# Another order of turns, loads and fc tiles in the first stage of a gated attention and quantized-MLP block

## The chip, the cores and the metric

The kernel runs on the 8 NeuronCores of one Trainium2 chip, all with the same program: each core takes 4 of the 32 batches, and all have their own copy of the MLP's weights. The metric is the device time of the slowest core in microseconds. Lower is better. Engines: PE is TensorE (PEld its weight loads), DVE is VectorE, ACT is ScalarE, POOL is GpSimd, SP is the sync engine, which issues DMAs.

## The reference

Per batch, 256 tokens by 512 features. First a cross-attention-like part with a tanh gelu, then an MLP whose inputs and weights are rounded in blocks of 32 to a shared exponent and 3 mantissa bits:

```python
x = x + tanh(g_xattn[0]) * einsum('etf,efh->eth', gelu_tanh(einsum('eth,efh->etf', layernorm(x), ctx)), ctx)
h = gelu(block_quant(layernorm(x)) @ block_quant(w_fc).T + b_fc)     # 512 -> 2048, exact gelu
x = x + tanh(g_ffn[0]) * (block_quant(h) @ block_quant(w_proj).T + b_proj)   # 2048 -> 512

def block_quant(v):      # blocks of 32 along the summed dimension
    e = floor(log2(max(abs(block))))
    return round(v / 2**(e - 3)) * 2**(e - 3)
```

## The kernel before, in words

A core has 1024 tokens, as 8 token tiles of 128 (two to a batch, `b` = 0 to 3), in two groups of four tiles (`g` = 0, 1). The MLP's hidden width of 2048 is 16 tiles of 128. The kernel is written engine by engine: each engine has one list of steps, run strictly in the order written, and semaphores tie the lists together. A scheduler is not involved; what the change edits are these lists.

**First stage, per batch.** VectorE (`stats1`), GpSimd (`norm1`) and VectorE or, for batches 2 and 3, ScalarE (`norm1`) normalize the token tiles. TensorE turns them with a transpose (`turn("xn", n)`) into one of four PSUM banks of `ps_t`, and ScalarE copies them out in pairs (`copy("xn", n)`). `scores(b)` multiplies by the context's columns into `ps_h`, ScalarE applies the gelu (`gelu1(b)`), `mix(m)` multiplies by the context's rows into `ps_o`, and VectorE adds the result to `x` (`residual1(m)`). For the second layernorm there are `stats2(b)` on VectorE, and `norm2(b)` on GpSimd and ScalarE.

**Rounding of the MLP's input and fc weights.** ScalarE takes the weights' magnitudes (`magnitudes_fc(c)`, for five loads c of 2, 2, 4, 4, 4 tiles), VectorE their block maxima and exponents (`magic_fc(c)`), and `turn("fc", n)` turns a tile and adds and takes away a magic number times the power of two in the same PSUM bank, which rounds it. ScalarE's `copy("fc", n)` casts a pair into `fcT`. The same for the normalized x (`round_x(b)` on VectorE, `turn("xq", n)`, `copy("xq", n)` into `xqT`); batch 3 is rounded on VectorE and turned by DMA instead.

**MLP.** `fc(g, t)` is four matmuls of 512 columns (one group's tokens) for hidden tile t, `gelu(g, t)` on ScalarE puts the result into `hid`, `magnitudes_four(g, c)` or `magnitudes(g, n)` takes magnitudes into a ring of two `habs` buffers, VectorE's `hidden_max(g, c)` their maxima and `hidden_scales(g)` the powers of two. `round_hidden(g, n)` rounds slices of `hid` into `hq`. The proj weights are rounded by ScalarE's `magnitudes_proj(c)` and VectorE's `proj_scales`, `proj_int` and `proj_rounded`. `project(g, n)` and `finish(m)` multiply; ScalarE and GpSimd finish tiles 0 to 3, VectorE (`residual2(m)`) tiles 4 to 7, and the results are stored.

Three ties matter to the change. A turn waits until the copy of the last user of its bank is done. `fc(0, t)` has two banks and waits for gelu t - 2. `fc(1, 0)` waits for every copy, the last of which is `copy("xq", 4)`:

```python
if t == 0:
    pe.wait_ge(copied, TURN["xq", GT - 1] + 1 if g == 0 else len(TURNS))
```

The table `TURNS` lists the turns in order; `copied` and `turned` count through it. Loads are issued by SP in the order of its list and share one queue.

Of the kernel before, what the change touches and what calls it, by code (L numbers as in the profile page):

```python
# [51 lines left out]
TURNS = [("xn", 0, 1), ("xn", 1, 1), ("xn", 2, 2), ("xn", 4, 2), ("fc", 0, 2), ("fc", 2, 2), ("xn", 6, 2),  # L52
         ("xq", 0, 2), ("fc", 4, 2), ("xq", 2, 2), ("fc", 6, 2), ("fc", 8, 2), ("fc", 10, 2), ("fc", 12, 2),
# [13 lines left out]
def gated_block(nc, x_dram, cols_dram, rows_dram, g_xattn, g_ffn, fc_dram, b_fc, proj_dram, b_proj, out_dram):  # L67
    place = {}

    with ExitStack() as stack:  # L70
# [305 lines left out]
        def _(pe):  # L376
# [153 lines left out]
            mix(3)  # L530
            turn("fc", 2)
            turn("fc", 3)
            turn("xn", 6)
            turn("xn", 7)
# [60 lines left out]
        def _(act):  # L595
# [106 lines left out]
            gelu1(1)
# [1 line left out]
            copy("xn", 4)
# [1 line left out]
            norm1(3)
            copy("fc", 0)
            magnitudes_fc(2)
            copy("fc", 2)
# [2 lines left out]
            magnitudes_proj(0)
# [1 line left out]
            magnitudes_proj(1)
# [409 lines left out]
```

## Time and profile before

| | us |
|---|---|
| median of 3 runs (lowest to highest) | 126.69 (126.11 to 126.95) |
| profiled run, its own time | 126.27 |
| span of its slowest core (core 5) | 124.1 |
| spans of the eight cores | 121.9 to 124.1 |
| busy on core 5: PE / DVE / ACT / POOL | 114.7 / 102.5 / 81.6 / 22.7 |

The profiled run's time is 2.2 us longer than the span of its slowest core, which runs from the core's first instruction to its last. Busy times are of core 5; the engines run beside each other, so they don't add up to the span.

### The profile page before, as it was taken

How to read it: one execution, taken by the hardware profiler on the slowest of the kernel's cores; microseconds unless marked ns; L12 is line 12 of the kernel's file. 1: busy time of each engine (PE TensorE's matmuls, PEld its weight loads, DVE VectorE, ACT ScalarE, POOL GpSimd, SP SyncE). 2: the span in 40 equal slices, each digit the busy share in tenths (PEclk: the TensorE clock that was granted, in tenths of full speed). 3: DMA queues.
4: the chain of work that ended last, by engine and by line, in shares of the span. 5: the costliest groups of instructions: out<-in, count | busy, mean ns of one | idle time of the engine just before them, and what ended most of it. 6: DMA issues, size and time to landing. Idle time of an engine off the chain costs nothing.

```text
span 124.1 us, 1644 instructions; the slowest of 8 cores (121.9 to 124.1 us)
## 1 busy us (share of the span) xinstructions
PE 114.7 (92%) x576; PEld 68.1 (55%) x576; DVE 102.5 (83%) x170; ACT 81.6 (66%) x95; POOL 22.7 (18%) x48
## 2 busy tenths in 40 slices
PE   4999999999999999999999975999999799999960
PEld 4989757666877864446636533444444244444420
DVE  1534458839984999999999999999999999999980
ACT  4421228699979999999999998689999105300000
POOL 2222042330300000052810000091042000460000
PEclk9999999999999999999999999999999999999999
DMA  2989999999999998200079016649929990099533
GB/s 66 269 236 304 316 297 311 357 325 333 338 315 319 337 359 277 75 3 0 0 141 195 7 23 183 217 80 194 203 41 137 184 181 3 2 116 155 149 114 143
DMA packets 8972, 22.65 MB, mean 183 GB/s; under 512 B 1924, under 2 KB 2436, under 8 KB 8068
## 3 DMA queue, kind: packets, MB, share of 16 engines
q1 hardware_dynamic: 6128, 17.31, 43.0%
q0 software_dynamic: 2832, 5.24, 26.4%
q8 instruction: 4, 0.07, 0.2%
q14 instruction: 4, 0.03, 0.1%
q10 hardware_dynamic: 4, 0.00, 0.0%
HBM read 14.95 MB, written 3.15 MB: 146 GB/s over the span
## 4 chain that ended last, share of the span: by engine, by line
DVE 59%; PE 23%; issue 8%; ACT 3%; DMA 3%; POOL 1%; POOLq 0%
DVE hq L991 13%; PE ps_h L419 9%; DVE projT L925 6%; DVE hq L999 5%; DVE projT L887 4%; PE ps_t L391 4%; PE ps_o L437 4%; DVE habs L944 3%; DVE xmax L816 3%; DVE fcT L864 3%; DVE hmax L947 3%; DMA x<-x_dram 3%; DVE x L1011 2%; DVE x L789 2%; PE ps_t L405 2%
## 5 line engine op out<-in xcount | busy, mean ns | idle before, releaser
L457 PE MATMUL ps_h<-xqT,fcT 128*128 128x512 bf16 x96 | 22.9, 379 | 2.2 <-ACT xqT L608 1.2
L457 PEld LDWEIGHTS ps_h<-xqT,fcT 128*128 128x128 bf16 x96 | 9.1, 98 | 15.0 <-issue 2.0
L642 ACT ACTIVATE hid<-ps_h,fc_bias 128x512 f32<-128x512 f32 x24 | 15.9, 688 | 1.7 <-PE ps_h L457 1.7
L991 DVE TENSOR_TENSOR hq<-hid,hinv 128x1024 int16<-128x1024 f32 (+3 forms) x13 | 16.9, 1300 | 0.0
L419 PE MATMUL ps_h<-norm,ctx 128*128 128x256 f32 x64 | 14.7, 383 | 0.2 <-ACT norm L608 0.2
L473 PE MATMUL ps_t<-projT,hq 128*128 128x512 bf16 x64 | 14.6, 379 | 0.0
L419 PEld LDWEIGHTS ps_h<-norm,ctx 128*128 128x128 f32 x64 | 12.0, 192 | 2.7 <-ACT norm L608 1.1
L437 PE MATMUL ps_o<-ctx,act 128*128 128x512 f32 x28 | 13.1, 596 | 0.0
L669 ACT ACTIVATE habs<-hid 128x2048 bf16<-128x2048 bf16 x6 | 11.5, 1909 | 0.2
L864 DVE TENSOR_TENSOR fcT<-fcT 128x512 bf16<-128x512 bf16 (+5 forms) x25 | 8.1, 323 | 3.3 <-ACT fcT L675 2.6
L473 PEld LDWEIGHTS ps_t<-projT,hq 128*128 128x128 bf16 x64 | 6.3, 98 | 7.5
L775 DVE BATCH_NORM_STATS2 bn<-x 128x6 f32<-128x512 f32 x8 | 5.2, 688 | 6.1 <-DMA x<-x_dram 6.0
L405 PEld LDWEIGHTS ps_t<-eye,fc_raw 128*128 128x128 f32 x64 | 8.0, 141 | 3.7 <-issue 1.0
L999 DVE TENSOR_TENSOR hq<-hq,hstep 128x1024 bf16<-128x1024 int16 (+3 forms) x13 | 9.5, 733 | 0.4
L405 PE MATMUL ps_t<-eye,fc_raw 128*128 128x128 f32 x64 | 9.6, 273 | 0.0
L503 PE MATMUL ps_o<-magic 128*128 128x128 bf16 x58 | 7.0, 313 | 1.8 <-DVE magic L1016 1.8
L473 PE MATMUL ps_o<-projT,hq 128*128 128x512 bf16 x32 | 7.6, 379 | 0.7 <-DVE hq L999 0.7
L608 ACT CAST fcT<-ps_t 128x1024 bf16<-128x1024 f32 x8 | 8.0, 1003 | 0.0
L608 ACT COPY norm<-ps_t 128x1024 f32<-128x1024 f32 (+1 forms) x5 | 4.2, 839 | 5.8 <-PE ps_t L391 5.8
L675 ACT ACTIVATE fcT<-fc_raw 128x2048 bf16<-128x2048 bf16 (+1 forms) x5 | 7.9, 1575 | 0.0
L437 PEld LDWEIGHTS ps_o<-ctx,act 128*128 128x128 f32 x28 | 5.2, 190 | 4.8 <-issue 4.3
L816 DVE TENSOR_REDUCE xmax<-x2n 128x32 f32<-128x1024 f32 x4 | 7.6, 1893 | 0.2 <-issue 0.2
(98 smaller groups left out, 193.7 us busy)
## 6 DMA issues: line engine op xcount, KB each, us to landing
fc_raw<-w_fc_dram SPq DMA_DIRECT2D x3, 1024.0 KB, 24.0
x<-x_dram SPq DMA_DIRECT2D x8, 256.0 KB, 9.1
ctx<-cols_dram SPq DMA_DIRECT2D x4, 512.0 KB, 14.7
ctx<-rows_dram SPq DMA_DIRECT2D x4, 512.0 KB, 19.0
proj_front<-w_proj_dram SPq DMA_DIRECT2D x2, 1024.0 KB, 21.9
proj_tail<-w_proj_dram SPq DMA_DIRECT2D x2, 1024.0 KB, 27.3
x<-y_bias POOLq DMA_DIRECT2D x2, 1024.0 KB, 9.6
out_dram<-x SPq DMA_DIRECT2D x8, 256.0 KB, 2.8
```

Of the source, the lines that this page charges most:

```text
L405: pe.matmul(whole[:, k, :], src[:, k * P:(k + 1) * P], eye[:], is_transpose=True, start=(k == 0), stop=False)
L419: mm = pe.matmul(scores_bank(b, c), cols[:, b, k, c * P:(c + 1) * P], xnT[:, b % RING, k, :], start=(k == 0), stop=(k == KT - 1))
L437: mm = pe.matmul(ps_o[:, m % MIX_RING, :], act1[:, b, c, m % MB * P:(m % MB + 1) * P], rows[:, b, c, :], start=(c == 0), stop=(c == FT - 1))
L457: mm = pe.matmul(hidden_bank(g, t), fcT[:, k, t * P:(t + 1) * P], xqT[:, k, TOK * g:TOK * (g + 1)], start=(k == 0), stop=(k == KT - 1))
L473: mm = pe.matmul(result_bank(GT * g + m), hq[g][:, t, m * P:(m + 1) * P], projT[:, t, :], start=(t == 0), stop=(t == HT - 1))
L608: nc.scalar.copy(dst.rearrange("p k (c n) -> p c k n", c=count), ps_t[:, bank:bank + count]).then_inc(copied, 1)
L642: nc.scalar.activation(hid[g][:, t, :], hidden_bank(g, t), ACT.Gelu, bias=fc_bias[:, t:t + 1]).then_inc(gelu_done, 1)
L669: nc.scalar.activation(habs[g][:, n % RING], upper(hid[g][:, HC * c:HC * (c + 1), :]), ACT.Abs).then_inc(habs_ready, 2)
L816: nc.vector.tensor_reduce(xmax[:].rearrange("p (m q) -> p m q", m=MB), src.rearrange("p m i q -> p m q i"), AX_X, ALU.max, apply_absolute_ ...
L864: nc.vector.tensor_tensor(low, low, high, ALU.max).then_inc(fcmax_done, 1)
L991: nc.vector.tensor_tensor(hq[g][:, at, tok].bitcast(I16), hid[g][:, at, tok], hinv[:, tok].unsqueeze(1).broadcast_to([P, end - t, tok.stop ...
L999: nc.vector.tensor_tensor(hq[g][:, at, tok], hq[g][:, at, tok].bitcast(I16), hstep[:, tok].unsqueeze(1).broadcast_to([P, end - t, tok.stop ...
```

## The change

The order of steps in the lists of SP, GpSimd, TensorE, ScalarE and VectorE is another one; no step is added, dropped or altered. In TensorE's list xn 6 and 7 are turned right behind `mix(3)`, and both xq pairs of the first group are turned, each behind a `scores`, ahead of fc 2 and 3 and the rest. Later turns of fc tiles stand one `fc(0, t)` or so earlier, the turns of xq 4 and 5 stand ahead of `fc(0, 14)`, and `fc(1, 15)` ahead of `project(0, 0)`. In SP's list x 6 and 7 go ahead of the fc weights, `fc(1)` and `fc(2)` behind proj loads.

```diff
-TURNS = [("xn", 0, 1), ("xn", 1, 1), ("xn", 2, 2), ("xn", 4, 2), ("fc", 0, 2), ("fc", 2, 2), ("xn", 6, 2),
-         ("xq", 0, 2), ("fc", 4, 2), ("xq", 2, 2), ("fc", 6, 2), ("fc", 8, 2), ("fc", 10, 2), ("fc", 12, 2),
+TURNS = [("xn", 0, 1), ("xn", 1, 1), ("xn", 2, 2), ("xn", 4, 2), ("xn", 6, 2), ("fc", 0, 2), ("xq", 0, 2),
+         ("xq", 2, 2), ("fc", 2, 2), ("fc", 4, 2), ("fc", 6, 2), ("fc", 8, 2), ("fc", 10, 2), ("fc", 12, 2),
...
@@ loads (SP) @@
             load_cols(1)
+            load_x(6)
+            load_x(7)
             load_fc(0)
             load_rows(1)
-            load_x(7)
-            load_x(6)
+            load_proj(0)
+            load_cols(2)
             load_fc(1)
-            load_fc(2)
-            load_cols(2)
-            load_proj(0)
             load_proj(1)
             load_cols(3)
+            load_fc(2)
+            load_fc_bias()
+            load_rows(2)
             load_fc(3)
-            load_rows(2)
-            load_fc_bias()
+            load_fc(4)
             load_proj(2)
-            load_fc(4)
...
@@ TensorE, end of the first stage @@
             fc(0, 8)
+            turn("fc", 12)
+            turn("fc", 13)
             fc(0, 9)
             fc(0, 10)
-            turn("fc", 12)
-            turn("fc", 13)
-            fc(0, 11)
             turn("fc", 14)
             turn("fc", 15)
-            for n in range(12, 16):
-                fc(0, n)
+            fc(0, 11)
+            fc(0, 12)
+            fc(0, 13)
             turn("xq", 4)
             turn("xq", 5)
...
@@ ScalarE, early @@
             norm1(2)
+            gelu1(1)
             magnitudes_fc(0)
-            gelu1(1)
+            norm1(3)
+            copy("xn", 4)
...
@@ VectorE @@
+            stats1(4)
             stats2(0)
+            residual1(2)
             magic_fc(0)
-            stats1(4)
-            magic_fc(1)
-            residual1(2)
...
+            hidden_max(0, 1)
             hidden_max(0, 2)
+            proj_int(3)
             hidden_max(0, 3)
             hidden_scales(0)
             hidden_magic()
-            proj_int(3)
```

What stands in the queues shows it at three places. TensorE at the end of the first stage, before: the four-matmul groups into `ps_h` are `fc(0, t)`, the rows on `fc_raw` turns of fc tiles 14 (in part) and 15, those on `x2n` turns of xq 4 and 5, and the last row is the first of the second group, `fc(1, 0)` and `fc(1, 1)`.

```order
L405 MATMUL ps_t<-eye,fc_raw 128x128 x4
L406 MATMUL ps_t<-magic,fcexp 128x512
L407 MATMUL ps_t<-minus,fcexp 128x512
L457 MATMUL ps_h<-xqT,fcT 128x512 x16
L405 MATMUL ps_t<-eye,x2n 128x128 x4
L406 MATMUL ps_t<-magic,xexp 128x512
L407 MATMUL ps_t<-minus,xexp 128x512
L405 MATMUL ps_t<-eye,x2n 128x128 x4
L406 MATMUL ps_t<-magic,xexp 128x512
L407 MATMUL ps_t<-minus,xexp 128x512
L457 MATMUL ps_h<-xqT,fcT 128x512 x8
```

The same place in the changed kernel:

```order
L404 MATMUL ps_t<-eye,fc_raw 128x128 x4
L405 MATMUL ps_t<-magic,fcexp 128x512
L406 MATMUL ps_t<-minus,fcexp 128x512
L456 MATMUL ps_h<-xqT,fcT 128x512 x12
L404 MATMUL ps_t<-eye,x2n 128x128 x4
L405 MATMUL ps_t<-magic,xexp 128x512
L406 MATMUL ps_t<-minus,xexp 128x512
L404 MATMUL ps_t<-eye,x2n 128x128 x4
L405 MATMUL ps_t<-magic,xexp 128x512
L406 MATMUL ps_t<-minus,xexp 128x512
L456 MATMUL ps_h<-xqT,fcT 128x512 x16
```

The xq turns now have `fc(0, 11)` to `fc(0, 13)` ahead of them, and `fc(0, 14)` and `fc(0, 15)` directly behind, in one row with `fc(1, 0)` and `fc(1, 1)`.

ScalarE at the end of the first stage, before: the rows into `hid` are gelus, those into `habs` magnitudes, the CASTs copies; the last row is `copy("xq", 4)`.

```order
L608 CAST fcT<-ps_t 128x2x4x128
L642 ACTIVATE hid_49<-ps_h,fc_bias 128x512
L658 ACTIVATE habs_53<-hid_49 128x1024
L642 ACTIVATE hid_49<-ps_h,fc_bias 128x512 x2
L658 ACTIVATE habs_53<-hid_49 128x1024
L608 CAST xqT<-ps_t 128x2x4x128
```

The same place in the changed kernel:

```order
L667 ACTIVATE habs_53<-hid_49 128x2048
L640 ACTIVATE hid_49<-ps_h,fc_bias 128x512 x2
L656 ACTIVATE habs_53<-hid_49 128x1024
L640 ACTIVATE hid_49<-ps_h,fc_bias 128x512 x2
L656 ACTIVATE habs_53<-hid_49 128x1024
L606 CAST xqT<-ps_t 128x2x4x128
```

The copy of fc 14 has moved up, and the order from `gelu(0, 13)` to the copy of xq 4 is as it was.

ScalarE early on, before: L614 is `norm1(2)`, L675 `magnitudes_fc(0)`, L624 `gelu1(1)`, L633 `norm2(0)`, the COPY that of xn 4.

```order
L614 ACTIVATE norm<-x,shift,rstd 128x512 x2
L675 ACTIVATE fcT<-fc_raw 128x2x4x128
L624 ACTIVATE act<-ps_h 128x512
L633 ACTIVATE x2n<-x,shift,rstd 128x512 x2
L608 COPY norm<-ps_t 128x2x4x128
```

The same place in the changed kernel:

```order
L612 ACTIVATE norm<-x,shift,rstd 128x512 x2
L622 ACTIVATE act<-ps_h 128x512
L673 ACTIVATE fcT<-fc_raw 128x2x4x128
L612 ACTIVATE norm<-x,shift,rstd 128x512 x2
L606 COPY norm<-ps_t 128x2x4x128
```

`magnitudes_fc(0)` has gone behind `gelu1(1)`, and `norm1(3)` has come up ahead of the copy of xn 4 and of `norm2(0)`.

## Rows read from the trace of the kernel before

**Rows 1.** Cores: span, mean granted TensorE clock.

```profile
core 1: 121.9 us, clock 1.000
...
core 5: 124.1 us, clock 0.998
```

**Rows 2.** The page's 40 slices of core 5, busy tenths.

```profile
PE   4999999999999999999999975999999799999960
...
ACT  4421228699979999999999998689999105300000
```

**Rows 3.** Windows of core 5: PE, PEld, DVE, ACT, POOL busy (instructions), clock, DMA.

```profile
22.78:77.27 54.49, 52.26 (x269) 32.64 (x266) 48.65 (x88) 53.00 (x57) 7.97 (x18) 1.00 0.64 196
...
77.27:119.72 42.45, 41.78 (x192) 18.61 (x192) 41.42 (x52) 20.15 (x25) 8.88 (x9) 1.00 0.70 123
```

**Rows 4.** Timeline, TensorE, core 5: start, length, instruction, [idle before <- releaser].

```profile
72.39 1.90 PE L457 MATMUL ps_h<-xqT,fcT 128*128 128x512 bf16 x8 [0.87 <-ACT fcT L608]
...
77.27 1.90 PE L457 MATMUL ps_h<-xqT,fcT 128*128 128x512 bf16 x8 [1.24 <-ACT xqT L608]
...
98.83 1.90 PE L473 MATMUL ps_o<-projT,hq 128*128 128x512 bf16 x8 [0.67 <-DVE hq L999]
...
112.65 7.07 PE L473 MATMUL ps_t<-projT,hq 128*128 128x512 bf16 x32
```

**Rows 5.** Timeline, ScalarE, core 5, 20 to 37 us.

```profile
20.23 1.04 ACT L675 ACTIVATE fcT<-fc_raw 128x1024 bf16<-128x1024 bf16 x1
22.78 0.60 ACT L624 ACTIVATE act<-ps_h 128x512 f32<-128x512 f32 x1 [1.51 <-PE ps_h L419]
...
36.71 1.01 ACT L608 CAST xqT<-ps_t 128x1024 bf16<-128x1024 f32 x1 [0.77 <-PE ps_t L407]
```

**Rows 6.** Timeline, ScalarE, core 5, from `gelu(0, 13)` to the xq copy.

```profile
72.22 0.70 ACT L642 ACTIVATE hid<-ps_h,fc_bias 128x512 f32<-128x512 f32 x1
73.01 1.06 ACT L658 ACTIVATE habs<-hid 128x1024 bf16<-128x1024 bf16 x1
73.97 1.25 ACT L642 ACTIVATE hid<-ps_h,fc_bias 128x512 f32<-128x512 f32 x2
75.25 1.06 ACT L658 ACTIVATE habs<-hid 128x1024 bf16<-128x1024 bf16 x1
76.22 0.99 ACT L608 CAST xqT<-ps_t 128x1024 bf16<-128x1024 f32 x1
```

**Rows 7.** Timeline, VectorE, core 5: the waits of the first stage, and `proj_int(3)`.

```profile
26.68 1.45 DVE L864 TENSOR_TENSOR fcT<-fcT 128x512 bf16<-128x512 bf16 x5 [2.24 <-ACT fcT L675]
...
39.56 2.74 DVE L887 TENSOR_TENSOR projT<-projT 128x2048 bf16<-128x2048 bf16 x4 [1.71 <-ACT projT L681]
...
80.23 2.28 DVE L925 TENSOR_TENSOR projT<-proj_tail,pinv 128x2048 int16<-128x2048 f32 x1
```

**Rows 8.** Load of `cols(3)`, core 5: SP's timeline, and us to landing.

```profile
14.18 1.07 SPq L222 DMA_DIRECT2D ctx<-cols_dram  x1
...
ctx<-cols_dram SPq DMA_DIRECT2D x1, 512.0 KB, 22.1
```

**Rows 9.** Last matmuls and later windows, cores 4 and 0; third last number is the clock.

```profile
111.28 7.07 PE L473 MATMUL ps_t<-projT,hq 128*128 128x512 bf16 x32
...
120.50:121.50 1.00, 0.00 (x0) 0.00 (x0) 0.00 (x0) 0.00 (x0) 0.00 (x0) 0.51 0.25 84
...
111.35 7.07 PE L473 MATMUL ps_t<-projT,hq 128*128 128x512 bf16 x31
...
123.50:124.00 0.50, 0.00 (x0) 0.00 (x0) 0.00 (x0) 0.00 (x0) 0.00 (x0) 0.79 0.00 0
```

**Rows 10.** Timeline, TensorE, first 11 us: core 7, then core 5 twice.

```profile
4.54 1.65 PE L503 MATMUL ps_o<-magic 128*128 128x128 bf16 x18
...
4.54 2.10 PE L503 MATMUL ps_o<-magic 128*128 128x128 bf16 x18
...
9.40 1.49 PE L503 MATMUL ps_o<-magic 128*128 128x128 bf16 x12
```

More of the change, by code:

```diff
@@ L358, in _ @@
             pool.wait_ge(power_ready, 1)
-            for n in range(0, 4):
+            for n in range(0, 5):
                 norm1(n)
             norm2(0)
-            norm1(4)
             norm2(1)
@@ L527, in _ @@
             mix(2)
+            mix(3)
+            turn("xn", 6)
+            turn("xn", 7)
             turn("fc", 0)
             turn("fc", 1)
[L530 to L534, printed above, removed]
             scores(2)
@@ L537, in _ @@
             turn("xq", 1)
-            turn("fc", 4)
-            turn("fc", 5)
+            scores(3)
             turn("xq", 2)
             turn("xq", 3)
-            scores(3)
-            turn("fc", 6)
-            turn("fc", 7)
+            turn("fc", 2)
+            turn("fc", 3)
+            mix(4)
             fc(0, 0)
+            mix(5)
             fc(0, 1)
-            mix(4)
-            mix(5)
             fc(0, 2)
+            for n in range(4, 8):
+                turn("fc", n)
             fc(0, 3)
+            fc(0, 4)
             mix(6)
+            fc(0, 5)
             mix(7)
-            fc(0, 4)
-            fc(0, 5)
             turn("fc", 8)
@@ L700, in _ @@
             norm1(2)
+            gelu1(1)
             magnitudes_fc(0)
[L702 removed]
+            norm1(3)
+            copy("xn", 4)
             norm2(0)
[L704 removed]
+            magnitudes_proj(0)
             magnitudes_fc(1)
[L706 to L709, printed above, removed]
             copy("xn", 6)
             norm2(1)
[L712 removed]
+            magnitudes_proj(1)
+            copy("fc", 0)
             copy("xq", 0)
[L714 to L726 removed]
+            gelu1(2)
+            magnitudes_fc(2)
+            gelu1(3)
+            copy("xq", 2)
+            load_gelu()
+            copy("fc", 2)
+            magnitudes_fc(3)
+            gelu(0, 0)
+            magnitudes_fc(4)
+            gelu(0, 1)
+            gelu(0, 2)
+            magnitudes_proj(2)
+            copy("fc", 4)
+            copy("fc", 6)
             gelu(0, 3)
+            gelu(0, 4)
+            magnitudes_proj(3)
+            gelu(0, 5)
             magnitudes_four(0, 0)
[L729 removed]
             norm2(2)
[L731 to L732 removed]
             copy("fc", 8)
             gelu(0, 6)
+            gelu(0, 7)
+            magnitudes_four(0, 1)
+            gelu(0, 8)
+            copy("fc", 10)
             norm2(3)
[L736 to L739 removed]
+            copy("fc", 12)
             gelu(0, 9)
             gelu(0, 10)
[L742 removed]
+            copy("fc", 14)
             gelu(0, 11)
@@ L745, in _ @@
             gelu(0, 12)
-            copy("fc", 14)
             gelu(0, 13)
@@ L752, in _ @@
             copy("xq", 4)
-            for n in range(0, 5):
+            for n in range(0, 4):
                 gelu(1, n)
             magnitudes_four(1, 0)
-            for n in range(5, 12):
+            for n in range(4, 12):
                 gelu(1, n)
@@ L1035, in _ @@
             round_x(0)
-            magic_fc(2)
+            magic_fc(1)
             round_x(1)
@@ L1039, in _ @@
             proj_int(0)
-            magic_fc(3)
+            magic_fc(2)
             proj_int(1)
@@ L1043, in _ @@
             residual1(5)
+            proj_rounded(0)
+            magic_fc(3)
             stats2(2)
@@ L1046, in _ @@
             residual1(6)
+            proj_scales(1)
+            hidden_max(0, 0)
             residual1(7)
             stats2(3)
-            hidden_max(0, 0)
             round_x(2)
-            proj_scales(1)
             proj_int(2)
+            round_x(3)
             hidden_max(0, 1)
-            round_x(3)
-            proj_rounded(0)
             hidden_max(0, 2)
+            proj_int(3)
             hidden_max(0, 3)
```

36 lines of the change are left out of this document (9 added, 27 removed).

## The prediction

> **What bounds the kernel now.** I read the cores first. All eight run the same queues, and the late ones set the time: core 5 takes 124.1 us, core 1 takes 121.9 [rows 1]. The page is of core 5, and so is every row here that names no other core. The profiled run took 126.27 us, 2.2 more than that span, and the median of the runs shown is 126.69.
>
> Next come the forty slices: from the third slice on TensorE is full, and from about the sixth ScalarE too [rows 2]. The windows make that exact. From 22.78 to 77.27, first stage, ScalarE is busy 53.00 of 54.49 us and TensorE 52.26. From 77.27 to 119.72, second token group and projection, TensorE is busy 41.78 of 42.45 and VectorE 41.42 [rows 3]. So until 77.27 two engines run level, and after it TensorE with VectorE right behind. TensorE's own rows show all that can be gained from an order: pauses of 0.87 us at 72.39, 1.24 at 77.27 and 0.67 at 98.83, 2.78 together; its last matmul ends at 112.65 + 7.07 = 119.72 [rows 4], VectorE adds the last residual, and the last store lands. The chain of waits names VectorE most (59%), since it has no idle time from 39.56 on [rows 7], but behind it TensorE has none either. Neither engine can give time alone.
>
> **What the change moves, and what it costs.** No instruction is added or removed; each queue holds the same work. So I ask, engine by engine, where idle time goes.
>
> ScalarE, early. Before, `magnitudes_fc(0)` starts at 20.23, runs 1.04 and lies inside the wait for `scores(1)`, which still ends with 1.51 us idle at 22.78 [rows 5]. Now it stands behind `gelu1(1)`: the wait grows to 2.5 us, and the 1.0 us of work falls into the stretch in which ScalarE is full. The rest up to `copy("xq", 4)` is the same set of work. Laid out anew with the durations of before, that queue meets one wait of about 0.7 us, ahead of the second xq copy, where before has 0.77 ahead of the first [rows 5], and short ones between a gelu and the magnitudes that read it, as before. So the copy of xq 4, which ends at 76.22 + 0.99 = 77.21 [rows 6], moves by +1.0 less what the short waits may give: I take +0.9, from 0 to +1.5.
>
> TensorE, first stage. The first pause, 0.87 us for the copy of fc 14, goes: that pair is now turned ahead of `fc(0, 11)`. All work ahead of `fc(1, 0)`, the xq 4 turns among it, then ends at about 75.86 - 0.87 = 75.0 (the end of the turns of before, 77.27 - 1.24 = 76.0, less the hand-over, less the pause). But it ends in another way: before, the turns of xq 4 stand last, and the wait behind them is 1.24 us [rows 4]. Now `fc(0, 14)` and `fc(0, 15)` stand last, and the xq copy hangs on ScalarE's queue, which is in the old order there: from the end of `gelu(0, 13)` at 72.22 + 0.70 = 72.9 it has magnitudes, two gelus, magnitudes and the copy, 4.3 us up to 77.21 [rows 6], of which only `fc(0, 15)` and perhaps half of `fc(0, 14)`, 0.86 us each, can lie beside it on TensorE. So TensorE stands still from about 75.0 to 77.27 + 0.9 = 78.2: **a pause of about 3 us**, 2.4 at the least if TensorE is on time, 1.4 if its stall of 0.87 stays and ScalarE isn't late. The work turned ahead buys nothing, because the copy waits for ScalarE and not for the turn.
>
> VectorE. It starts the proj chain earlier: `proj_scales(0)` starts at 39.56 behind a wait of 1.71, and `magic_fc(1)` at 26.68 behind 2.24 [rows 7]. In the new order both waits go; a new one of about 3 us opens ahead of `residual1(2)`, which now has nothing but the statistics in front of it until `mix(2)` is done at 25.4. By my layout VectorE comes about 2 us earlier to the end of the stage, and does `proj_int(3)` (2.28 us, at 80.23 before [rows 7]) ahead of `hidden_max(0, 3)`, which has to wait for ScalarE anyway. Thus `round_hidden(0, 2)` is ready in time and the pause of 0.67 at 98.83 goes. Cover: if ScalarE is over 2 us late, that gain is lost again.
>
> The loads. `fc(2)` falls from fifteenth to nineteenth place and has as many bytes ahead of it and in it as `cols(3)` had, which was issued at 14.18 and landed 22.1 later, at 36.3 [rows 8]. ScalarE asks for it at about 37.2 in my layout: hidden, by 0.9 us. On a core that is 1 to 2 us ahead it is a wait of up to 1 us, but those have that much to spare. Other loads, `fc(0)`, `rows(1)`, `fc(1)`, come 2 to 5 us later by the same count and stay ahead of their use; x 6 and 7 come 3.5 us earlier.
>
> GpSimd. `norm1(4)` stands ahead of `norm2(0)`, some 1.4 us later for that, and ScalarE isn't yet waiting for it: nothing.
>
> Sum, clock held: 124.1 + 0.9 - 0.67 = 124.3 us on core 5, +0.2: no difference.
>
> **The clock.** This is where I chose. All matmuls from 10.88 us on run at the full pace, through pauses of 1.24 us and, on core 7, of 1.5. A pause of 3 us is shown at one place only, behind the last matmul, and there the granted clock falls from 1.0 to 0.5, from 2.4 to 1.2 GHz. On core 4 the last matmul ends at 111.28 + 7.07 = 118.35, and the window from 120.50 has a mean of 0.51, so it fell at 120.5, **2.2 us after**. On core 0 it ends at 118.42 and the last half microsecond has 0.79, a fall at 123.8, 5.4 us after [rows 9]. Read off likewise, the eight cores give 2.1, 2.1, 2.2, 2.4, 3.7, 4.0, 4.8 and 5.4. So a pause of 2.4 or more, straight behind full work, outlasts what four of eight cores needed. With six cores within 1 us of the slowest, it is near certain that a late one falls.
>
> Its price comes from the start, where matmuls run at half pace first: on core 7 eighteen matmuls of 128 columns from 4.54 take 1.65 us, the same row on core 5 2.10, and on core 5 twelve from 9.40 still take 1.49, 107 ns each and not 56 [rows 10]. Matmuls begin at 1.78 on both, so the half pace lasted 3.8 us on core 7 and 8.9 on core 5 (the granted clock's column reads 1.0 there all the same, so pace is the better witness). A cold stretch costs half its length: 1.9 us, at most 4.4. Part of it may lie in the pause itself, so I take 1.7, at the short end since the matmuls behind the pause come without a gap. They are `fc(1, ...)` of 0.22 us each, with TensorE the bound to the end, so nothing gives it back: VectorE, 2 us ahead, only waits.
>
> The Trainium skill bears on it in two places of its page "TensorE: Matmul & The Clock Gate". Its section "HAM oscillation — how this bites in real kernels" has an idle stretch throw the array back to the half clock, to be paid in the matmuls that follow; by that the time is the forecast's. Its closing table, "Why this matters for your kernels", puts the danger at pauses somewhat longer than the one I find, so by its letter the clock would hold and the sum would be the first rival's. The falls at 2.1 to 2.4 us in this trace speak against that letter, and the trace decides.
>
> Forecast: 124.1 + 0.9 - 0.67 + 1.7 = 126.0 on core 5, +1.9; on the median 126.69 + 1.9 = **128.6 us**. If it is only a neighbour at 123.8 that falls, 0.3 less; if the cold stretch is longer, up to 130.5.
>
> **Rivals.**
> - The pause is there and the clock holds. For: core 7's 1.5 us did no harm, four of eight cores took 3.7 us or more. Against: one late core is enough. 126.69 + 0.2 = 126.9.
> - Faster: ScalarE isn't later. If `copy("xq", 4)` is done by the time TensorE is through `fc(0, 15)`, all three pauses close: 126.69 - 2.8 = 123.9. It decides at a ScalarE that ends its queue by 75.2, 2 us earlier than now, with 53.00 of 54.49 us busy [rows 3]. It has that idle time only ahead of 22.78, and the change moves work the other way. Half of it, 125.3, needs the same thing.
> - More waits on ScalarE, clock aside: `hidden_max(0, 1)` now stands behind `round_x(3)` and ends, laid out, at 73.3, just when the magnitudes that reuse its buffer are due; `norm2(3)` is as close. One us late on either is one us on the end: 128 to 129.
> - The change doing something else than it says: the queues of TensorE, ScalarE and VectorE do show the new order, so none.
>
> **How the numbers follow.** This kernel can't be told from no change within 1% (1.27 us). Clock falls: 0.56, mostly 127.7 to 130. Pause alone: 0.27, at 126.9, from 126.3 to 127.5. Closed pauses: 0.08. More waits: 0.09. Slower than 127.96 are three quarters of the first and most of the last, 0.49; faster than 125.4 is 0.07; the rest, 0.44, within 1%. Range 126.2 to 129.9: it leaves out the faster rival, the lowest of the second case and the longest cold stretches, and holds the first case whole otherwise.
>
> **What would show it.** A pause on TensorE of 2.4 to 3.3 us ahead of the first L456 into ps_h of the second group, put down to the xq copy, at about 75 to 78 us. Behind it, on some cores, a granted clock of 0.5 and 512-column matmuls at about 430 ns apart and not 216. No pause of 0.87 before it and none of 0.67 at 99. ScalarE idle 2.5 us ahead of `gelu1(1)`; VectorE 3 us ahead of `residual1(2)`, then none to the stage's end. I am wrong if the pause is under 2 us, or if no core falls in it; if `fc(2)` holds ScalarE up, the count of bytes was wrong.

## The result, and the profile after

| | before | after |
|---|---|---|
| median, us (lowest to highest undisturbed, runs) | 126.03 (125.23 to 126.99, 19) | 127.78 (126.42 to 128.64, 20) |
| profiled run, its own time, us | 126.27 | 128.42 |
| spans of the eight cores, us | 121.9 to 124.1 | 122.5 to 125.5 |
| ratio after / before, 95% interval | | 1.0118 (1.009 to 1.0146) |

The changed kernel is slower by 1.2%, some 1.5 us, by the ratio, and by 1.75 us from median to median; the forecast said 1.9 and 128.6 us. In some runs the granted clock of many cores also drops to 0.81 for part or all of the time, whatever the kernel, so ratios here compare kernels that both have it or leave the longer runs out (four of the twenty above).

The cores come first again, as in [rows 1]: span and mean granted TensorE clock. Here the clock tells the cores apart.

```profile
core 0: 122.5 us, clock 1.000
...
core 3: 125.2 us, clock 0.968
core 4: 123.3 us, clock 1.000
...
core 6: 124.9 us, clock 0.986
core 7: 125.5 us, clock 0.966
```

The page is of core 3. In its forty slices, answering [rows 2], look at the two columns where PE dips and at the granted clock, which falls there and nowhere else before the end:

```profile
PE   4999999999999999999999964999999999999980
...
PEclk9999999999999999999999996579999999999997
```

The timeline of TensorE around the stage's end answers [rows 4]. First core 0, then core 7. The pauses of 0.87 and 0.67 us are gone from both; one of 2.9 or 3.05 us stands ahead of `fc(1, 0)`, put down to the xq copy. Eight matmuls of 512 columns span 1.90 us behind it on core 0, as before; on core 7 they span 3.59, the next eight 3.13, and only the third group is back at 1.89.

```profile
72.32 1.89 PE L456 MATMUL ps_h<-xqT,fcT 128*128 128x512 bf16 x7
77.11 1.90 PE L456 MATMUL ps_h<-xqT,fcT 128*128 128x512 bf16 x8 [2.90 <-ACT xqT L606]
```

```profile
76.90 3.59 PE L456 MATMUL ps_h<-xqT,fcT 128*128 128x512 bf16 x8 [3.05 <-ACT xqT L606]
80.29 3.13 PE L456 MATMUL ps_t<-xqT,fcT 128*128 128x512 bf16 x8
83.26 1.89 PE L456 MATMUL ps_h<-xqT,fcT 128*128 128x512 bf16 x8
```

The windows of 2 us over the same place show the clock itself (third number from the end): core 0 stays at 1.00, 2.4 GHz; core 2 is back within the second window; core 7 is at 0.50, 1.2 GHz, through three and part of a fourth.

```profile
78.00:80.00 2.00, 2.00 (x11) 0.94 (x10) 1.83 (x7) 1.47 (x3) 0.00 (x0) 1.00 0.00 0
```

```profile
76.00:78.00 2.00, 1.53 (x4) 0.58 (x5) 1.86 (x5) 0.41 (x1) 0.00 (x0) 0.50 0.84 307
78.00:80.00 2.00, 2.00 (x8) 0.79 (x7) 1.90 (x6) 0.96 (x2) 0.17 (x1) 0.71 0.00 0
```

```profile
76.00:78.00 2.00, 1.10 (x3) 0.43 (x4) 1.90 (x5) 0.85 (x1) 0.00 (x0) 0.50 0.94 313
78.00:80.00 2.00, 2.00 (x6) 0.72 (x5) 1.86 (x7) 0.69 (x1) 0.00 (x0) 0.50 0.00 0
80.00:82.00 2.00, 2.00 (x7) 0.60 (x6) 2.00 (x2) 0.69 (x1) 1.67 (x2) 0.50 0.00 0
82.00:84.00 2.00, 2.00 (x9) 0.87 (x8) 2.00 (x2) 1.23 (x2) 1.50 (x2) 0.80 1.01 180
```

The two windows of [rows 3] on core 0, where the clock held, show what the order does without it: a first stage of 55.13 us, and a second of 41.71, in which TensorE has no idle time left.

```profile
21.98:77.11 55.13, 51.96 (x265) 32.68 (x266) 50.60 (x90) 53.81 (x58) 7.43 (x17) 1.00 0.70 208
77.11:118.82 41.71, 41.55 (x189) 18.63 (x192) 39.60 (x51) 20.14 (x25) 8.89 (x9) 1.00 0.68 119
```

ScalarE's rows of core 6 answer [rows 5] and [rows 6]. Its wait ahead of `gelu1(1)` is 2.46 us and was 1.51; the later one, 0.76, is now ahead of the second xq copy and not the first; and the end of the stage is the old sequence of magnitudes, gelus, magnitudes and copy.

```profile
22.46 0.60 ACT L622 ACTIVATE act<-ps_h 128x512 f32<-128x512 f32 x1 [2.46 <-PE ps_h L418]
...
39.94 1.01 ACT L606 CAST xqT<-ps_t 128x1024 bf16<-128x1024 f32 x1 [0.76 <-PE ps_t L406]
...
73.33 1.06 ACT L656 ACTIVATE habs<-hid 128x1024 bf16<-128x1024 bf16 x1
74.29 1.25 ACT L640 ACTIVATE hid<-ps_h,fc_bias 128x512 f32<-128x512 f32 x2
75.57 1.06 ACT L656 ACTIVATE habs<-hid 128x1024 bf16<-128x1024 bf16 x1
76.53 0.99 ACT L606 CAST xqT<-ps_t 128x1024 bf16<-128x1024 f32 x1
```

VectorE's on core 0 answer [rows 7]: one wait of 3.15 us ahead of `residual1(2)` and `proj_int(3)`, counted from `scores(1)`, 5.6 us earlier than in [rows 7].

```profile
24.65 0.75 DVE L787 SCALAR_TENSOR_TENSOR x<-ps_o,gate,x 128x512 f32<-128x512 f32 x1 [3.15 <-PE ps_o L436]
...
73.86 2.28 DVE L923 TENSOR_TENSOR projT<-proj_tail,pinv 128x2048 int16<-128x2048 f32 x1
```

**Where the time went.** Cut each core's run at two starts of TensorE's: of `scores(1)`, and of `fc(1, 0)`.

| | scores(1) to fc(1, 0) | fc(1, 0) to the last matmul's end | from there to the span's end |
|---|---|---|---|
| before, all eight cores | 58.30 to 58.32 | 42.45 to 42.47 | 3.97 to 5.45, mean 4.60 |
| after, clock held (cores 0, 4) | 58.95, 60.09 | 41.71, 41.71 | 3.68, 3.68 |
| after, one short stretch at 0.5 (1, 2, 5, 6) | 58.94, 58.95, 59.07, 58.94 | 43.40, 43.04, 43.02, 43.41 | 3.57 to 3.91 |
| after, twice as long a stretch (3, 7) | 59.38, 59.10 | 44.67, 44.61 | 3.58, 3.99 |

The spans are printed to 0.1 us, so the last column is good to 0.05. So four amounts: +0.65 at the least in the first part, 0.88 on the mean; -0.75 in the second for the order; +1.3 to +1.7 there for a short stretch at half clock and +2.9 for a long one, 1.49 on the mean; and -0.88 behind the last matmul. They sum to +0.74, and the mean of the eight spans did move from 123.19 to 123.93. The time is the slowest core's, though, and the clock sets the cores apart. Core 7 against core 5 of before is 1.17 earlier at `scores(1)` (17.80, was 18.97), +0.80 in the first part, +2.15 in the second, -0.39 behind it: +1.4, from 124.1 to 125.5. The run's own time is 2.9 us above that span, where it was 2.2 before and is 2.2 on the mean of the twenty runs; no core's trace shows the 0.7 more.

The last of the four is the stores'. VectorE's last rows on core 0 before, and then after:

```profile
117.14 0.74 DVE L1011 SCALAR_TENSOR_TENSOR x<-ps_h,gate,x 128x512 f32<-128x512 f32 x1
117.80 1.41 DVE L1011 SCALAR_TENSOR_TENSOR x<-ps_t,gate,x 128x512 f32<-128x512 f32 x2
```

```profile
115.55 0.74 DVE L1009 SCALAR_TENSOR_TENSOR x<-ps_h,gate,x 128x512 f32<-128x512 f32 x1
...
118.00 1.61 DVE L1009 SCALAR_TENSOR_TENSOR x<-ps_t,gate,x 128x512 f32<-128x512 f32 x2 [1.05 <-PE ps_t L472]
```

Both end 0.79 us behind the last matmul. But before, three residuals ran back to back, and the span ends 4.19 us behind them (123.4 less 119.21); after, `residual2(5)` is 2.4 us ahead of the last two, and the span ends 2.89 behind them (122.5 less 119.61). Three stores at once against two is the likely cause; it is argued from these rows and not shown, as no run tested it alone.

The twenty timed runs list a mean clock and a span for each core, 160 in all. With a clock of 0.995 or more there are 42, of 122.5 us on average; with 0.979 to 0.987, 111, of 124.3; with 0.966 to 0.968, seven, of 125.6. Three cores of four fall, so no run escapes: the slowest core lists 0.979 to 0.987 in fifteen of the twenty and 0.966 to 0.968 in five.

### The profile page after: what moved, and what is told of

The parts are those of the page before. It is cut to its first block, busy times and chain, and to the rows that moved or that the text cites. A ratio compares the mean times of both kernels' runs of the same rounds, so it can differ in the third digit from the quotient of the medians.

```text
span 125.2 us, 1644 instructions; the slowest of 8 cores (122.5 to 125.5 us)
## 1 busy us (share of the span) xinstructions
PE 116.4 (93%) x576; PEld 67.6 (54%) x576; DVE 102.8 (82%) x170; ACT 81.6 (65%) x95; POOL 22.2 (18%) x48
## 3 DMA queue, kind: packets, MB, share of 16 engines
HBM read 14.95 MB, written 3.15 MB: 145 GB/s over the span
## 4 chain that ended last, share of the span: by engine, by line
PE 36%; ACT 22%; DMA 21%; SPq 16%; issue 1%; DVE 1%; ACTq 0%
DMA proj_tail<-w_proj_dram 21%; PE ps_t L472 11%; PE ps_h L456 7%; SPq L229 7%; PE ps_t L456 7%; ACT hid L640 6%; PE ps_o L472 6%; PE ps_h L472 6%; ACT habs L667 4%; ACT fcT L606 4%; SPq L219 4%; ACT projT L679 3%; ACT x2n L631 2%; SPq L222 2%; ACT habs L656 2%; SPq L225 2%
## 5 line engine op out<-in xcount | busy, mean ns | idle before, releaser
L456 PE MATMUL ps_h<-xqT,fcT 128*128 128x512 bf16 x96 | 24.9, 400 | 3.2 <-ACT xqT L606 2.9
L787 DVE SCALAR_TENSOR_TENSOR x<-ps_o,gate,x 128x512 f32<-128x512 f32 x8 | 5.9, 746 | 3.9 <-PE ps_o L436 3.9
L456 PE MATMUL ps_t<-xqT,fcT 128*128 128x512 bf16 x32 | 8.9, 428 | 0.0
L502 PE MATMUL ps_o<-magic 128*128 128x128 bf16 x58 | 6.1, 289 | 1.8 <-DVE magic L1014 1.8
```

Of the source, the lines that this page charges most:

```text
L456: mm = pe.matmul(hidden_bank(g, t), fcT[:, k, t * P:(t + 1) * P], xqT[:, k, TOK * g:TOK * (g + 1)], start=(k == 0), stop=(k == KT - 1))
```

## Experiments

Twelve runs of ten kernels, in three groups; the kernels of a group share a chip. In the first and the third group most cores showed a granted clock of 0.81 for most of the run, in the second for 8 to 15 us early on, on most cores. The second and the third are both on record as chip 4, so this does not go with the chip's number.

**1 to 3. The pause filled.** Dummy matmuls (128 columns, into a bank that nobody reads) go into the pause of the changed kernel, nothing else is touched. Forty-four of them, run twice, and eighteen:

```diff
             fc(0, 14)
             fc(0, 15)
+            pe.wait_ge(x2_ready, MT - 1)
+            warm(44)
             for n in range(0, 16):
```

> The changed kernel with 44 dummy matmuls of 128 columns (56 ns each, 2.5 us) on TensorE in the pause of 2.9 us ahead of fc(1, 0). They write a PSUM bank that the next projection overwrites. Clock theory: the pause shrinks to about 0.5 us, no core's granted clock falls there, and the time comes down to that of the kernel before, ratio 0.998 to 1.003. Rival (ScalarE's queue and the new order cost the time themselves, the clock is a bystander): fc(1, 0) starts no earlier than now, and the ratio stays at about 1.012.

> The changed kernel with 44 dummy matmuls in the pause, timed a second time for the same reason. Cores at full clock showed a pause of 0.44 us and no fall. Clock theory: ratio 0.996 to 1.003. Rival: 1.012.

> The same with 18 dummy matmuls, 1.0 us, at the pause's start: 1.9 us of standing still are left. Clock theory: shorter than the shortest time to a fall behind the last matmul (2.1 us), so no core falls and the ratio is 0.998 to 1.004. If any pause of this kind throws the clock, with less chance, some of the eight cores still fall and the ratio is 1.005 to 1.012. Rival as above: 1.012.

In the first group (medians near 144 us for all kernels, so no ratio) four cores were undisturbed. All four take 41.7 us from `fc(1, 0)` to the last matmul's end, as in the changed kernel where the clock held. Cores 1 and 4 end 100.79 and 100.67 us after the start of `scores(1)`, where a held clock had given 100.66 on core 0 of the changed kernel; cores 5 and 0 end at 101.40 and 102.62, what they lost lies ahead of `fc(1, 0)`. Core 1:

```profile
73.76 2.62 PE L502 MATMUL ps_o<-magic 128*128 128x128 bf16 x44
76.82 1.90 PE L456 MATMUL ps_h<-xqT,fcT 128*128 128x512 bf16 x8 [0.44 <-ACT xqT L608]
```

`fc(1, 0)` starts no earlier, the xq copy is as late as ever, and only the idle time ahead of it is shorter. The second group gives the time: ratio 0.9924 (0.9879 to 0.9968) to the kernel before, no core at 0.5 behind the pause, and 41.71 to 41.73 us from `fc(1, 0)` to the end on all eight cores. That is below the 0.996 that was expected at the least. In the same group the kernel of experiment 7, the changed one but for one early step, has the pause of 2.90 us, six fallen cores and a ratio of 1.0023. So work that computes nothing is worth 1.0% here, 1.1 us from median to median. That is the clock's share, shown; the changed kernel's own 1.0118 comes from another chip.

With eighteen matmuls the pause is 1.90 us, and the two undisturbed cores don't fall; they end at 100.68 and 100.67. Two cores are few, but the six at 0.81, where the pause came out at 1.59, don't fall either. And the eight timed runs list 32 cores without 0.81, all with a mean clock of 0.993 or more, where 118 of the changed kernel's 160 have 0.987 or less. The same holds for the 32 of the forty-four matmuls and the 32 of experiment 4.

```profile
76.61 1.90 PE L456 MATMUL ps_h<-xqT,fcT 128*128 128x512 bf16 x8 [1.90 <-ACT xqT L608]
```

**4, 5. The last turns put back**, the same kernel in two groups. All else of the change stays.

```diff
-            turn("xq", 4)
-            turn("xq", 5)
             fc(0, 14)
             fc(0, 15)
+            turn("xq", 4)
+            turn("xq", 5)
```

> The changed kernel with the turns of xq 4 and 5 put back behind fc(0, 15), nothing else. The same idle time in TensorE's list now lies in two pauses, about 1.6 us ahead of fc(0, 14) (it waits for gelu(0, 12)) and about 1.5 us ahead of fc(1, 0), which starts at the same time. Clock theory: no fall, ratio 0.998 to 1.003. Rival: the sum of idle time counts, not its shape: 1.012, no change.

> The changed kernel with the turns of xq 4 and 5 put back behind fc(0, 15), timed a second time, since half of the chip ran its matmuls at 0.81 of the clock in most runs of the first, those of the kernel before too. Cores at full clock showed two pauses of 1.58 and 1.16 us and no fall. Clock theory: ratio to the kernel before 0.994 to 1.003. Rival (the order's idle time itself costs): 1.012.

On all cores of both groups the pause is split in two by work, 3.6 us of it where the clock is full, and nothing falls. The second group's ratio is 0.9914 (0.9881 to 0.9946), again below what was expected. Core 3 of it:

```profile
72.79 1.89 PE L456 MATMUL ps_h<-xqT,fcT 128*128 128x512 bf16 x8 [1.58 <-ACT hid L640]
...
77.58 1.90 PE L456 MATMUL ps_h<-xqT,fcT 128*128 128x512 bf16 x8 [1.17 <-ACT xqT L606]
```

The two waits sum to 2.75 us, nearly the one of 2.90: the same idle time brings no fall when it is cut up. So one pair of lines of this large change makes the loss, and the rest of it is worth 0.9%, or 1.1 us, in the second group. On the undisturbed cores of the first it is less: a mean span of 122.2 us on 32 of them, and 122.7 on 56 of the kernel before. Of that, 0.1 lies between `scores(1)` and the last matmul (100.67 or 100.68 on cores 0, 1, 3 and 6, 100.76 before; cores 2 and 7 end at 100.93 and 101.55), the rest behind it, where these cores take 3.4 to 3.7 us.

**6. The copy moved forward.** On ScalarE `copy("xq", 4)` goes straight behind `magnitudes(0, 6)`, ahead of two gelus and `magnitudes(0, 7)`.

```diff
             magnitudes(0, 6)
+            copy("xq", 4)
             gelu(0, 14)
             gelu(0, 15)
             magnitudes(0, 7)
-            copy("xq", 4)
```

> The changed kernel with ScalarE's copy of xq 4 moved up, from behind magnitudes(0, 7) to behind magnitudes(0, 6): the turn is done by then. fc(1, 0) then waits only for gelu(0, 14), about 1.6 us earlier than now, and the pause shrinks to about 1.3 us. Clock theory: no fall, so the 1.5 us of the clock come back and up to 1.6 more, less what VectorE takes back, since magnitudes(0, 7) and with it hidden_max(0, 3) come 0.9 us later: ratio 0.988 to 0.997. Rival: only the direct gain of up to 1.6 us against the changed kernel, ratio 1.000 to 1.007.

Two cores ran at 0.81 (no ratio), but of the six undisturbed ones four end 100.22 to 100.25 us after `scores(1)`, 0.4 earlier than any above; the other two wait longer for the DMA that turns batch 3, and end 0.3 and 0.7 later. Where that DMA is in time the pause is 1.33 us and has another owner, the gelu that frees the hidden bank (core 0):

```profile
73.49 0.99 ACT L606 CAST xqT<-ps_t 128x1024 bf16<-128x1024 f32 x1
74.38 1.27 ACT L640 ACTIVATE hid<-ps_h,fc_bias 128x512 f32<-128x512 f32 x2
```

```profile
75.22 1.89 PE L456 MATMUL ps_h<-xqT,fcT 128*128 128x512 bf16 x8 [1.33 <-ACT hid L640]
```

The copy starts 55.7 us after `scores(1)` and not 57.9; 2.2 us off the copy take 1.6 off the pause, then the gelus have it. Of the 1.6, 1.1 is lost again: from `fc(1, 0)` to the last matmul's end it is 42.8 us on these cores and not 41.7, mostly because the last two matmuls wait for VectorE's hq (0.50 us of idle time there). Behind the last matmul it is 4.2 to 4.9 us, where experiment 4 has 3.4 to 3.7. So on whole spans nothing is left: 122.8 us on 36 undisturbed cores, 122.2 in experiment 4, 122.7 before.

**7. My first term tested.** The prediction put ScalarE's delay down to `magnitudes_fc(0)`, moved out of the wait ahead of `gelu1(1)`. Here that move alone is undone.

```diff
-            gelu1(1)
             magnitudes_fc(0)
+            gelu1(1)
```

> The changed kernel with ScalarE's magnitudes_fc(0) put back ahead of gelu1(1), into the wait for scores(1), nothing else. If that step moves 1.0 us of work out of a wait and into the full stretch, as the prediction's sum has it, the copy of xq 4 ends 1.0 us earlier (57.9 us behind the start of scores(1) and not 58.9) and the pause is 1.9 us; by the clock theory no core falls, and the ratio is 0.990 to 0.998. If the step was free, the copy stays where it is, the pause stays at 2.9, cores fall, and the ratio is 1.01.

The term falls. Ratio 1.0023 (0.9989 to 1.0057), the pause is 2.89 or 2.90 us on all cores, and six of eight fall. ScalarE does start `norm1(3)` earlier, but loses it again in two waits, one for GpSimd ahead of `norm2(1)` and a longer one ahead of the second xq copy (core 6; the rows of the changed kernel's core 6 above have 0.76 and no other):

```profile
30.42 1.52 ACT L631 ACTIVATE x2n<-x,shift,rstd 128x512 f32<-128x512 f32 x2 [0.65 <-POOL shift L312]
...
39.28 1.01 ACT L606 CAST xqT<-ps_t 128x1024 bf16<-128x1024 f32 x1 [0.96 <-PE ps_t L406]
```

`scores(1)` starts at 17.99 on this core, at 18.64 on the other one, so the copy stands 21.29 and 21.30 us behind it: TensorE sets it, and all that ScalarE does ahead of it is free.

Where the +0.65 does come from is open. I first took this copy for the place: before, ScalarE waits for TensorE at the first xq copy, 17.74 us behind `scores(1)`, now at the second, 21.30 behind, and from there to `copy("xq", 4)` it takes 39.51 us before (36.71 to 76.22 in [rows 5, 6]) and 36.59 now (39.94 to 76.53). But 17.74 + 39.51 and 21.30 + 36.59 are the copy's own start in either kernel, 57.25 and 57.89, so that sum fits whatever the cause. And in both kernels ScalarE waits for TensorE again further on: before at 33.29 behind `scores(1)`, 0.18 us for the matmuls of an `fc(0, t)`, now at 36.84, some 0.1 us for the same. Experiment 12 shows that such short waits count.

The ratio was expected at 0.990 to 0.998, or at 1.01 if the step was free; it lies between. The changed kernel's 1.0118 is from another chip, where the kernel before takes 126.03 us and not 127.53, and isn't comparable with it.

**8. The moves together.** `copy_early`, plus `magnitudes_fc(0)` back, plus two moves on VectorE.

```diff
# ScalarE
+            magnitudes_fc(0)      # ahead of gelu1(1)
+            copy("xq", 4)         # behind magnitudes(0, 6)
# VectorE
+            magic_fc(0)           # ahead of residual1(2)
+            proj_rounded(1)       # ahead of hidden_max(0, 3)
```

> Four steps of the changed kernel moved: ScalarE's copy of xq 4 behind magnitudes(0, 6), its magnitudes_fc(0) ahead of gelu1(1), VectorE's magic_fc(0) ahead of residual1(2) (into a wait of 3.15 us), and proj_rounded(1) ahead of hidden_max(0, 3) (into one of 0.94). fc(1, 0) starts about 2.5 us earlier than in the changed kernel, with a pause of 0.3 to 0.5 us, and VectorE keeps up: last matmul about 98.1 us behind the start of scores(1), where the kernel before has 100.75. Both parts of my sum right: ratio to the kernel before 0.975 to 0.985. If VectorE turns out to be the end's bound, 0.985 to 0.995. If idle time doesn't count as I say, 1.00 or more.

Ratio 0.9849 (0.9787 to 0.991), the lowest of the study, on six runs; the interval reaches into that of experiments 1 and 5. The end came 100.7 to 101.2 us after `scores(1)` on cores 0 to 3, which had 9 us of clock at 0.81 early on, and not 98.1: the pause stayed 1.33, since `magnitudes_fc(0)` gives nothing, and the second stage got a wait of 0.3 to 0.7 us for the DMA of hq. Core 0:

```profile
76.61 1.89 PE L456 MATMUL ps_h<-xqT,fcT 128*128 128x512 bf16 x8 [1.33 <-ACT hid L640]
101.38 1.90 PE L472 MATMUL ps_o<-projT,hq 128*128 128x512 bf16 x8 [0.34 <-DMA hq<-hid]
```

**9. The changed kernel again**, in the third group.

> The changed kernel once more, beside the kernels of this call. Clock theory: the pause ahead of fc(1,0) is 2.9 us again, the granted clock is 0.5 behind it on more than half of the cores, a core whose clock holds takes 100.7 us from the start of scores(1) to the last matmul's end and one with a single stretch 102 to 102.4; ratio 1.006 to 1.016 to the kernel before. Rival, that the loss lies in ScalarE's order and not in the clock: the late cores would be late without a stretch at 0.5.

Ratio 1.0155 (1.0111 to 1.0198). Pauses of 2.90 us (2.77 where the clock was at 0.81), six of eight cores at 0.5 behind them. The cores at full clock repeat the table: from `fc(1, 0)` to the end 41.72 on cores 0 and 5, which held, 43.40 on 1 and 4, which fell. So a stretch costs 1.68 here, at the upper end of the 1.3 to 1.7 of the table.

**10. The pause without the change.** The kernel before, with ScalarE made late: two Abs more ahead of `magnitudes(0, 7)`, which writes the same tile again.

```diff
+            nc.scalar.activation(habs[0][:, 1, 2:4, :], upper(hid[0][:, 14:16, :]), ACT.Abs).then_inc(again, 1)
+            nc.scalar.activation(habs[0][:, 1, 2:3, :], upper(hid[0][:, 14:15, :]), ACT.Abs).then_inc(again, 1)
             magnitudes(0, 7)
             copy("xq", 4)
```

> The kernel before, with two more Abs of hidden tiles on ScalarE ahead of magnitudes(0, 7) (1024 and 512 columns, written again by the step that follows, so nothing else changes). They take about 1.8 us with their hand-overs, so the last pause of the first stage grows from 1.24 to about 3.0 us, and everything behind it comes 1.8 us later. Clock theory, here without any part of the change: the granted clock falls to 0.5 behind the pause on more than half of the cores, and each of those loses a further 1.3 to 1.7 us: ratio 1.020 to 1.030. Rival, that a long pause alone is harmless and the falls come from the changed order: 1.8 us and no fall, ratio 1.012 to 1.016.

Ratio 1.0206 (1.0172 to 1.0241), the lower end of the clock theory's, and clear of the rival's 1.016 at most. All its cores ran at 0.81, where TensorE needs longer for the work ahead, so the pause came out at 2.42 us. Behind it seven of eight cores fell. Core 6 didn't, and is the control: 50.59 us from `fc(1, 0)` to the end, the others 51.65 to 51.90, 1.1 to 1.3 more. The first two matmul groups of core 3, and then the first of core 6:

```profile
88.98 2.75 PE L458 MATMUL ps_h<-xqT,fcT 128*128 128x512 bf16 x8 [2.42 <-ACT xqT L609]
91.52 3.14 PE L458 MATMUL ps_t<-xqT,fcT 128*128 128x512 bf16 x8
```

```profile
88.36 2.27 PE L458 MATMUL ps_h<-xqT,fcT 128*128 128x512 bf16 x8 [2.42 <-ACT xqT L609]
```

And core 3's clock, at 0.81 ahead of the pause and behind the stretch, 0.56 and 0.54 in it:

```profile
88.00:90.00 2.00, 1.02 (x4) 0.44 (x5) 1.84 (x4) 0.92 (x2) 0.00 (x0) 0.81 0.00 0
90.00:92.00 2.00, 2.00 (x7) 0.71 (x6) 1.86 (x7) 0.92 (x2) 0.00 (x0) 0.56 0.00 0
92.00:94.00 2.00, 2.00 (x7) 0.72 (x6) 2.00 (x2) 0.98 (x2) 1.66 (x2) 0.54 0.00 0
94.00:98.00 4.00, 4.00 (x17) 1.69 (x16) 2.81 (x2) 3.10 (x4) 1.50 (x2) 0.81 1.06 184
```

No line of the change is in this kernel, so the long pause is enough; experiments 1 to 5 showed that it is needed.

**11. The wait at the second xq copy.** `magnitudes_fc(3)` goes into it, and its load one place forward.

```diff
# ScalarE
             gelu1(3)
+            magnitudes_fc(3)
             copy("xq", 2)
             load_gelu()
             copy("fc", 2)
-            magnitudes_fc(3)
# SP
+            load_fc(3)
             load_rows(2)
-            load_fc(3)
```

> The changed kernel with magnitudes_fc(3) moved on ScalarE from behind copy fc 2 to ahead of copy xq 2, where ScalarE waits 0.76 us for TensorE's turn, and its load moved ahead of rows(2) so that it has landed. Meeting-point theory: what sets copy xq 4 is the work behind ScalarE's last wait for TensorE, 21.3 us after scores(1) starts, and magnitudes_fc(0) had no part in it. Then this move closes the wait and fc(1, 0) starts 0.6 to 0.76 us earlier: 58.2 to 58.35 us after scores(1) and not 58.95, with a pause of 2.15 to 2.3. Rival, that some other wait takes it up again as it did with magnitudes_fc(0): 58.9. For the clock this is a pause between 1.9 us, which held it, and 2.9, which did not: if it holds on all cores the ratio is 0.995 to 1.002, if half of them fall 1.003 to 1.012.

Both expectations missed. The wait for TensorE closes and one for the load opens, 0.86 us on core 2 and 2.05 on core 3, the only cores at full clock. `fc(1, 0)` starts 60.5 and 60.9 us after `scores(1)`, where 58.2 to 58.35 or 58.9 was expected. The pause stays 2.9 (2.77 at 0.81), six of eight cores fall behind it once more, and the time, 146.54 us beside 146.76 for the changed kernel in the same group, tells nothing. Core 2:

```profile
39.70 1.91 ACT L673 ACTIVATE fcT<-fc_raw 128x2048 bf16<-128x2048 bf16 x1 [0.86 <-DMA fc_raw<-w_fc_dram]
```

**12. Both together**: the edit of 6 on the kernel of 11.

> copy_early and xq_wait together: copy xq 4 straight behind magnitudes(0, 6), and magnitudes_fc(3) ahead of copy xq 2. If both gains add up, the pause of 1.33 us becomes 0.6 to 0.8, the clock holds, and the last matmul ends 99.6 to 100.2 us after scores(1) starts, limited at the end by VectorE's hq: ratio 0.985 to 0.992 to the kernel before. If VectorE or a load sets the end instead, 100.2 to 100.7 and a ratio of 0.99 to 0.997.

Ratio 0.9916 (0.9877 to 0.9956). Core 6, at full clock, pauses 1.33 us and ends at 100.24, exactly as in 6: the second edit adds nothing. The reason isn't that of 11, for on this core the load was in time and the wait at the second xq copy did close. Core 6, and then core 3 of experiment 6, `scores(1)` at 19.01 and 17.70:

```profile
39.41 1.93 ACT L673 ACTIVATE fcT<-fc_raw 128x2048 bf16<-128x2048 bf16 x1
...
48.07 0.69 ACT L640 ACTIVATE hid<-ps_h,fc_bias 128x512 f32<-128x512 f32 x1 [0.18 <-PE ps_h L456]
...
55.85 0.69 ACT L640 ACTIVATE hid<-ps_h,fc_bias 128x512 f32<-128x512 f32 x1
```

```profile
54.54 0.69 ACT L640 ACTIVATE hid<-ps_h,fc_bias 128x512 f32<-128x512 f32 x1
```

After `copy("xq", 2)` ScalarE reaches its first gelu 25.68 us behind `scores(1)` and not 26.43, 0.75 ahead. By the gelu at 36.84 it has lost all of it in short waits for TensorE, and stands there on both cores. So the second xq copy isn't the last meeting of the two engines: TensorE, which has had no pause since `scores(1)`, holds ScalarE again at 36.84, in the changed kernel too (55.48 less 18.64 on core 6). Core 7, the other one at full clock, met the load (2.25 us) and ends at 101.58. The ratio, on cores most of which ran at 0.81, is then that of moving the copy.

## Why the prediction was right, and where its steps missed

Direction, mechanism and place were right: 127.78 us lies within the range, 0.8 below the forecast of 128.6. Most of the 0.8 is the starting point: the three runs shown had a median of 126.69, all twenty 126.03. Of the step itself, +1.9 was forecast and +1.75 came, by a sum whose terms missed and made up for each other, which is luck in part.

**The pause** was forecast at about 3 us, 2.4 to 3.3, ahead of `fc(1, 0)`. It is 2.9 on seven cores and 3.05 on one. That it takes the place of the 0.87, that 0.67 goes as well, that ScalarE idles 2.5 us ahead of `gelu1(1)` and VectorE 3 us ahead of `residual1(2)` all stands in the rows.

**The clock's term** was +1.7, from 1.9 less a part hidden in the pause. A single stretch measured 1.3 to 1.7, a long one 2.9; the mean over the eight cores is 1.5. The way to price it, half the length of a cold stretch read from the start of the run [rows 10], held. That it would fall on "some cores" was too cautious: 74% of them did. Behind the last matmul only four of eight had fallen within 2.4 us, and the next at 3.7, so those falls gave half and not three quarters.

The Trainium skill's page "TensorE: Matmul & The Clock Gate" spoke on both sides. What its section "HAM oscillation — how this bites in real kernels" describes happened: the idle stretch threw the array back to the half clock, and the matmuls behind it paid. The closing table "Why this matters for your kernels" puts the danger at pauses somewhat longer than this one. A pause of 2.90 us lies close to that, but the 2.42 of experiment 10 does not, and they were long enough on six and seven cores of eight, so the measurement decides.

**ScalarE's term**, +0.9 because 1.0 us of work was to fall into the full stretch, came out at +0.65 on the cores without other trouble, for another reason. The step that failed is the cause: I took the queue to be one full stretch from `gelu1(1)` on, but it has a meeting with TensorE in it, and work ahead of such a meeting is free. I had even read the two waits, 0.77 at the first xq copy and about 0.7 at the second, and had not asked what lies behind each. Experiment 7 shows that undoing the move gives nothing. What the +0.65 comes from instead stays open: experiment 12 shows that ScalarE meets TensorE again 36.84 us behind `scores(1)`, so TensorE's order up to there is the place to look.

**The loads.** `fc(2)` was to be hidden by 0.9 us. It wasn't on every core: core 4 waited 0.55 us for `fc(1)`, 0.17 for proj and 0.65 for `fc(2)`, and so reached `fc(1, 0)` 1.1 us later than core 0 did by the same count.

```profile
29.25 1.06 ACT L673 ACTIVATE fcT<-fc_raw 128x1024 bf16<-128x1024 bf16 x1 [0.55 <-DMA fc_raw<-w_fc_dram]
...
37.68 1.91 ACT L673 ACTIVATE fcT<-fc_raw 128x2048 bf16<-128x2048 bf16 x1 [0.65 <-DMA fc_raw<-w_fc_dram]
```

Core 4's clock held, so in this profile it cost nothing at the end; with a long stretch on top it would have set the time (123.3 + 2.9). Before, no core strayed from 58.30 by more than 0.02. The count of bytes in the queue put the landing at 36.3 us and ScalarE's request at 37.2; on core 4 the wait for it ended at 37.7. So the count was off by more than its cover of 0.9, and I should have priced it from 0 to 1.

**The sum** was +0.9 - 0.67 + 1.7 = +1.9. Measured on the mean core it is +0.88 (0.65 of it on every core, the rest mostly the loads), -0.75, +1.49 and -0.88, the term I hadn't at all: I had followed the matmuls to the end and taken the last store as given. The first term was right in size by luck, two errors that met. On core 7, which set the time, the terms are +0.80, -0.75, +2.90 and -0.39, and -1.17 since core 5 of before had started that much later: +1.4. The clock I had sized by one stretch, and in this run a core with a long one decides (in fifteen of the twenty it is one with a short one); the gain at the end and the core's early start more than paid for it.

**The rivals.** "The clock holds" would have given 126.9, +0.2. It happens on a quarter of the cores, and the time is the slowest one's. When experiments hold the clock, the kernel is 0.8% faster and not 0.2 us slower: +0.65 - 0.75 - 0.9 makes -1.0, and the ratios of 0.9924 and 0.9914 are -1.0 and -1.1. The rival lacked the same last term. The two sides of this are from different chips, though, and on the mean core of the second group the gain is 0.5 to 0.6 us. "Faster" needed a ScalarE 2 us earlier; experiment 6 made the copy 2.2 us earlier, in a way that I hadn't looked for, and the pauses didn't all close, as the gelus and then VectorE held the end.

## What to carry to other kernels

When an order gathers idle time in one place, look at how long the wait becomes, not only at how much idle time there is in sum: 2.75 us in two pieces brought no fall here, 2.90 in one cost 1.3 to 2.9 us more on the cores that fell. To find what sets a late step, go back to the last place where its engine waits for another, however short the wait; work ahead of that place is free. And where a pause can't be closed, the cheapest cure is to leave a piece of real work in the middle of it.

## What the runs showed that I had not expected

The stretches at half clock come in two lengths only, one twice the other: cores 1, 2, 5 and 6 of the changed kernel lost 1.3 to 1.7 us, cores 3 and 7 lost 2.9. Identical pauses of 2.90 us behind identical work gave all three outcomes, none, short and long, on cores of the same run.

A core at a granted clock of 0.81 falls to 0.5 as well and comes back to 0.81, not to 1.0. There the stretch costs 1.1 to 1.3 us, less than from full clock, since there is less to lose. And 0.81 for most of a run makes every kernel here some 18 us longer (143.5 to 145.1 us for the kernel before, in sixteen runs), many times what the change does, so kernels had to be compared within one group.
